# Loads as contiguous DRAM blocks, and both blocks of the first group ahead of Wi, in an eight-core recurrent block

## The chip, the cores and the metric

One Trainium2 chip. The program runs on 8 NeuronCores at once, four on each die. Every core computes one batch entry with the same instructions, and no core waits for another. The metric is the device time in microseconds of the slowest core.

## What is computed

Each core has one x of 1024 tokens by 256 channels. It is normalised over its channels, and two branches of the result are added to it (float32 throughout; H = 384):

```python
xn = _layernorm(x, axis=-1)
# branch 1, a gated linear recurrence
gate = einsum('bsd,hd->bsh', xn, Wg);  u = einsum('bsd,hd->bsh', xn, Wi)
y = causal depthwise conv(u, 4 taps) + conv_b
ig = sigmoid(y @ lru_Wi.T + lru_bi);  rg = sigmoid(y @ lru_Wg.T + lru_bg)
alpha = exp(-8 * softplus(lam) * rg);  beta = sqrt(1 - alpha**2 + 1e-6)
h[t] = alpha[t] * h[t-1] + (beta * ig * y)[t]
a = (gelu(gate) * h) @ Wo.T
# branch 2
xr, xk = mu * xn + (1 - mu) * (xn one token earlier), with mu_r and mu_k
f = sigmoid(xr @ W_r) * (square(relu(xk @ W_k)) @ W_v)
return x + a + f
```

## The kernel before, in words

The 1024 tokens are cut into two groups, A and B, of 512; a group is four tiles of 128 tokens, and two tiles make a half. Each engine has one list of instructions, written out by hand, with semaphores between the lists. Channels stand on the partitions after a transpose on TensorE (PE).

**Loads.** SyncE (SP) issues all loads, in one queue, in this order (lines 261 to 274): tile 0 and tile 1 of group A (128 KB each, in 1 KB rows, one per partition), Wi, tiles 2 and 3 of A in one transfer (256 KB), the small parameters, Wg, W_k, W_r, lru_Wi, lru_Wg, then all of x of group B (512 KB) and W_v and Wo. All weights lie in one DRAM matrix of 128 rows by 6144 columns, and a weight is a range of its columns (`stored`, line 168): for each partition one piece, of 3 KB for Wi and Wg, 2 KB for W_k, W_r and W_v, 3 KB for Wo and 4.5 KB for lru_Wi and lru_Wg, and the pieces of two neighbouring partitions start 24 KB apart. Behind the loads SP waits until group A is normalised (line 277), and then loads the transposed x over it, for the residual.

**The start of group A.** These steps follow one another, each on its engine's list:
- VectorE (DVE) takes the statistics of tiles 0 and 1 (`statistics`, line 667, instructions at L673; each waits for its tile's transfer), then their variance (L679), the reciprocal of the deviation (L686) and the normalised tiles (`normalise`, L689); then the same for tiles 2 and 3.
- ScalarE (ACT, lines 600 to 617) does in this order: the deviation of half 0 (`deviation(0)`, L520); the rounding of Wi to its high part (`round_weight`, L511), which waits for Wi; the high part of the transposed half 0, k = 0 (L527); `deviation(1)`; the high part of half 0, k = 1; the whole of transposed half 0 (`take_xt`, L531); the rounding of Wg; both high parts of half 1 (L527); the whole of half 1; the rounding of lru_Wi; then u (`take_u`, L538 and L539).
- GpSimd (POOL) makes the low part of each weight, raw minus high (`split_weight`, L870), in the order Wi, Wg, lru_Wi, lru_Wg.
- PE does nine warm-up matmuls, the transposes of half 0 (L319), and then `project_u_half(0)`: three matmuls with the high part of Wi for k = 0, three for k = 1, six with the low part (behind POOL), then the transposes of half 1, and after these six matmuls with the low part of x, and half 1 of u (L291).
- DVE goes on with the low part of the transposed x (L696), the difference to the token before (L706), the mixes xk and xr (L713) and the convolution (L734).

Group B's statistics come behind group A's convolution on DVE.

Of the kernel before, what the change touches and what calls it, by code (L numbers as in the profile page):

```python
# [11 lines left out]
P = 128  # L12
T = 512
TT = T // P
HALF = TT // 2
HT = T // 2
GROUPS = 2
A, B = 0, 1
# [30 lines left out]
def packed_columns(WCOL, names):  # L49

    at, out = 0, {}
    for name in names:
        out[name] = at
        at += WCOL[name][1] * WCOL[name][2]
    return out, at


def hawk_rwkv_block(nc: bass.Bass, x: bass.AP, x_t: bass.AP, weights: bass.AP, params: bass.AP, out_t: bass.AP, D, H):
# [8 lines left out]
    KD, KH = D // P, H // P  # L67
# [2 lines left out]
    SPLIT = ("Wi", "Wg", "lru_Wi", "lru_Wg")  # L70
    SCOL, STOTAL = packed_columns(WCOL, SPLIT)
    FCOL, FTOTAL = packed_columns(WCOL, ("W_k", "W_r", "W_v", "Wo"))
    assert x.shape[0] == GROUPS * T and T == 512 and KD == 2 and KH == 3 and D == HT

    x_groups = x.rearrange("(g j p) d -> g p j d", p=P, j=TT)
    xt_groups = x_t.rearrange("(k p) (g t) -> g p k t", p=P, t=T)
    out_groups = out_t.rearrange("(k p) (g t) -> g p k t", p=P, t=T)

    with ExitStack() as ctx:
        def sb(name, shape, dt=F32):  # L80
            return ctx.enter_context(nc.sbuf_tensor(name, shape, dt))

        def sem(name):
            return ctx.enter_context(nc.semaphore(name))

        def sems(name, n):
            return [sem(f"{name}{k}") for k in range(n)]
# [33 lines left out]
        x_in = [sb(f"x_in{g}", [P, TT, D]) for g in range(GROUPS)]  # L121
# [34 lines left out]
        def full(name):  # L156
            _, k, n = WCOL[name]
            return w_full[:, FCOL[name]:FCOL[name] + k * n]
# [5 lines left out]
        def whole(tile, name):  # L164
            _, k, n = WCOL[name]
            return tile[:, SCOL[name]:SCOL[name] + k * n]

        def stored(name):
            at, k, n = WCOL[name]
            return weights[:, at:at + k * n]  # L170

        def pcol(name, k=0, n=1):
            at = PCOL[name][0]
# [13 lines left out]
        half_tiles = [slice(0, HALF), slice(HALF, TT)]  # L187
# [14 lines left out]
        setup_pool = sem("setup_pool")  # L202
        halo_ready = sem("halo_ready")
        xres_loaded = sems("xres_loaded", GROUPS)
        x_loaded = sems("x_loaded", 4)

        stats_ready = sem("stats_ready")
        var_ready = sem("var_ready")
# [51 lines left out]
        @block.sync  # L260
        def _(sp_eng):
            def load_weight(name):
                sp_eng.dma_start(raw[name], stored(name)).then_inc(w_loaded[name], 16)

            for n, tiles in enumerate((slice(0, 1), slice(1, 2), slice(2, 4))):
                if n == 2:
                    load_weight("Wi")
                sp_eng.dma_start(x_in[A][:, tiles, :], x_groups[A][:, tiles, :]).then_inc(x_loaded[n], 16)
            sp_eng.dma_start(par[:, :], params).then_inc(p_loaded, 16)
            for name in ("Wg", "W_k", "W_r", "lru_Wi", "lru_Wg"):  # L270
                load_weight(name)
            sp_eng.dma_start(x_in[B][:, :, :], x_groups[B]).then_inc(x_loaded[3], 16)
            for name in ("W_v", "Wo"):
                load_weight(name)

            for g in range(GROUPS):
                sp_eng.wait_ge(xn_ready, (g + 1) * TT)
                sp_eng.dma_start(x_res[g], xt_groups[g]).then_inc(xres_loaded[g], 16)

            for c in range(KD):  # L280
                sp_eng.wait_ge(outA_ready, c + 1)
                sp_eng.dma_start(out_groups[A][:, c, :], acc[A][:, c, :]).then_inc(out_stored, 16)
            for n, (c, t) in enumerate(end_parts):
                sp_eng.wait_ge(outB_ready, n + 1)
                sp_eng.dma_start(out_groups[B][:, c, t], acc[B][:, c, t]).then_inc(out_stored, 16)
            sp_eng.wait_ge(out_stored, 16 * (KD + len(end_parts)))
# [370 lines left out]
        def _(dve):  # L657
# [8 lines left out]

            def statistics(chunk, g, tiles):
                for j in tiles:
                    if g == A:
                        dve.wait_ge(x_loaded[min(j, 2)], 16)  # L670
                    else:
                        dve.wait_ge(x_loaded[3], 16)
                    e = V.bn_stats(stats[:, j, :], x_in[g][:, j, :])  # L673
                e.then_inc(stats_ready, 1)

# [118 lines left out]
            V.memset(u[:, :, 0:HALO], 0.0).then_inc(halo_ready, 1)  # L794
            first, second, every = range(0, HALF), range(HALF, TT), range(TT)
            statistics(0, A, first)
            variance(0, first)
            normalise(0, A, first)
            statistics(1, A, second)
            variance(1, second)  # L800
            normalise(1, A, second)
# [11 lines left out]
            convolve(A)  # L813
            dve.wait_ge(xt_ready, XT_STEP[2])
            statistics(2, B, every)
            variance(2, every)
            dve.wait_ge(var_ready, 3)
# [146 lines left out]
```

## Time and profile before

| | us |
|---|---|
| median of 3 runs (lowest, highest) | 93.70 (92.96, 93.88) |
| the profiled execution, its own time | 94.64 |
| its span, slowest core (core 1) | 92.9 |
| spans of the 8 cores | 89.6, 92.9, 91.0, 91.8, 90.9, 92.4, 92.2, 91.8 |
| mean granted TensorE clock, core 0, core 1 | 0.981, 0.945 |
| busy on core 1: PE, DVE, ACT, POOL | 82.1, 69.8, 53.8, 31.4 |

The span runs from the first to the last instruction of one core; the time of the execution is 1.7 us longer. Starts are counted from the start of the core's span. An entry in square brackets is the idle time of the engine ahead of the instruction, and what ended it. PE is TensorE's matmul and PEld its weight load; an engine name with a q is its sequencer, so SPq is the queue that issues the DMAs.

### The profile page before, as it was taken

To read this page: it belongs to the slowest core of one execution; us is meant where nothing else is said; L and a number is where in the kernel's file an instruction comes from. 1 tells how busy PE (TensorE), PEld (TensorE's weight loads), DVE (VectorE), ACT (ScalarE), POOL (GpSimd) and SP (SyncE) were. 2 spreads that over 40 slices of the span, in tenths; PEclk is the share of its full clock that TensorE was granted. 3 is DMA by queue.
4 is the path that set the end of the run, shared out by engine and by line. 5 is a ranking of instruction groups with operands and counts; after the bars stand their busy time and mean duration, and the time that the engine had idled before them with its cause. 6 is when DMAs were issued, how large, how long until landed. Compare 5 with 4: busy or idle time off the path is not lost.

```text
span 92.9 us, 923 instructions; the slowest of 8 cores (89.6 to 92.9 us)
## 1 busy us (share of the span) xinstructions
PE 82.1 (88%) x304; PEld 56.5 (61%) x304; DVE 69.8 (75%) x104; ACT 53.8 (58%) x75; POOL 31.4 (34%) x40
## 2 busy tenths in 40 slices
PE   3941479999999999999999999999999999997950
PEld 3930379988544788888864784448864478741410
DVE  0260489999999997919923299999997877899960
ACT  6012275469946796185149999999209999410000
POOL 3000717560000089879840002920000870067000
PEclk9997555599999999999999999999999999999999
DMA  1979999840000000060000000000000000200035
GB/s 45 126 145 262 318 323 308 324 185 3 0 0 7 4 0 0 9 217 0 0 0 4 0 7 0 0 0 0 0 0 0 0 0 0 113 0 0 0 134 205
DMA packets 3652, 6.36 MB, mean 68 GB/s; under 512 B 448, under 2 KB 1728, under 8 KB 3648
## 3 DMA queue, kind: packets, MB, share of 16 engines
q1 hardware_dynamic: 3648, 6.31, 23.2%
q8 instruction: 2, 0.03, 0.2%
q14 instruction: 2, 0.02, 0.1%
HBM read 5.26 MB, written 1.05 MB: 68 GB/s over the span
## 4 chain that ended last, share of the span: by engine, by line
DVE 39%; ACT 17%; POOL 13%; DMA 9%; issue 8%; PE 7%; POOLq 2%; SPq 1%; DVEq 0%; ACTq 0%
DVE y L734 13%; DMA x_in<-x 9%; PE psA L291 5%; POOL sp L886 4%; DVE xk L713 4%; ACT alpha L582 3%; ACT L596 3%; DVE hb L833 3%; DVE std L818 2%; DVE y_hi L742 2%; DVE y_lo L746 2%; DVE stats L673 2%; POOL sp L887 2%; ACT a L576 2%; PE psB L291 2%
## 5 line engine op out<-in xcount | busy, mean ns | idle before, releaser
L734 DVE SCALAR_TENSOR_TENSOR y<-u,par,y 128x512 f32<-128x512 f32 x18 | 14.7, 859 | 5.2 <-ACT y L539 5.2
L870 POOL TENSOR_TENSOR w_lo<-hb,w_hi 128x768 fp32r<-128x768 f32 (+1 forms) x3 | 6.8, 2261 | 22.7 <-ACT w_hi L511 22.7
L291 PE MATMUL psA<-xt_hi,w_hi 128*128 128x256 f32 (+1 forms) x18 | 6.2, 448 | 4.0 <-ACT xt_hi L527 4.0
L291 PE MATMUL psA<-z,w_full 128*128 128x512 f32 x18 | 8.6, 603 | 0.7 <-POOL z L921 0.7
L673 DVE BATCH_NORM_STATS2 stats<-x_in 128x6 f32<-128x256 f32 x8 | 3.0, 417 | 7.2 <-DMA x_in<-x 7.2
L596 ACT ACT_TABLE_LOAD x6 | 7.7, 1283 | 0.8 <-PEq L956 0.7
L917 POOL TENSOR_TENSOR a<-alpha 128x512 f32<-128x512 f32 x3 | 4.1, 1366 | 11.0 <-ACT alpha L582 11.0
L291 PE MATMUL psC<-ksq,w_full 128*128 128x512 f32 x16 | 7.2, 592 | 0.0
L291 PEld LDWEIGHTS psA<-xt_hi,w_hi 128*128 128x128 f32 x18 | 4.0, 278 | 5.0 <-ACT w_hi L511 3.0
L576 ACT ACTIVATE a<-psA,half_bg 128x512 f32<-128x512 f32 x6 | 3.9, 689 | 5.0 <-DVE hb L833 4.1
L914 POOL TENSOR_TENSOR acc<-acc,x_in 128x1024 f32<-128x1024 f32 x1 | 3.5, 3457 | 9.9 <-DVE acc L774 9.9
L291 PE MATMUL psB<-y_hi,w_hi 128*128 128x512 f32 x18 | 6.7, 436 | 0.0
L582 ACT ACTIVATE alpha<-a,half_c 128x512 f32<-128x512 f32 x6 | 4.8, 813 | 3.1 <-POOL full_c L893 3.1
L291 PE MATMUL psA<-y_hi,w_hi 128*128 128x512 f32 x18 | 6.4, 418 | 0.0
L291 PEld LDWEIGHTS psA<-z,w_full 128*128 128x128 f32 x18 | 3.2, 189 | 5.1 <-issue 2.9
L291 PE MATMUL psB<-y_hi,w_lo 128*128 128x512 f32 x18 | 5.9, 391 | 0.0
L291 PE MATMUL psA<-y_hi,w_lo 128*128 128x512 f32 x18 | 5.9, 390 | 0.0
L853 DVE TENSOR_TENSOR_SCAN hb<-alpha,hb 128x512 f32<-128x512 f32 x3 | 5.6, 1875 | 0.1
L921 POOL TENSOR_TENSOR z<-z,hb 128x512 f32<-128x512 f32 x2 | 3.2, 1594 | 6.5 <-DVE hb L853 6.5
L713 DVE SCALAR_TENSOR_TENSOR xk<-xr,par,xt 128x512 f32<-128x512 f32 x4 | 5.1, 1319 | 0.1
L291 PE MATMUL psB<-ident 128*128 128x128 f32 x18 | 3.8, 398 | 1.5 <-POOL minus_half L899 1.5
L571 ACT ACTIVATE hb<-psB,half_bi 128x512 f32<-128x512 f32 x6 | 3.9, 684 | 2.0 <-PE psB L291 2.0
(112 smaller groups left out, 197.7 us busy)
## 6 DMA issues: line engine op xcount, KB each, us to landing
x_in<-x_t SPq DMA_DIRECT2D x2, 512.0 KB, 6.3
hb<-weights SPq DMA_DIRECT2D x2, 384.0 KB, 7.8
out_t<-acc SPq DMA_DIRECT2D x3, 256.0 KB, 2.1
a<-weights SPq DMA_DIRECT2D x1, 576.0 KB, 8.4
hb<-weights SPq DMA_DIRECT2D x1, 576.0 KB, 9.2
w_full<-weights SPq DMA_DIRECT2D x2, 256.0 KB, 8.7
x_in<-x SPq DMA_DIRECT2D x1, 512.0 KB, 11.0
w_full<-weights SPq DMA_DIRECT2D x1, 384.0 KB, 10.9
```

What stands on the lines that cost most here:

```text
L291: return nc.tensor.matmul(dst, lhs, rhs, start=start, stop=stop)
L571: nc.scalar.activation(hb[g][:, c, :], ig_psum[g][:, c, :], ACT.Tanh, scale=0.5, bias=half_bi[:, c:c + 1]).then_inc(ig_taken[c], 1)
L576: nc.scalar.activation(a2[:, c, :], rg_psum[g][:, c, :], ACT.Tanh, scale=0.5, bias=half_bg[:, c:c + 1]).then_inc(rg_taken[c], 1)
L582: e = nc.scalar.activation(alpha[:, c, :], a2[:, c, :], ACT.Exp, scale=half_c[:, c:c + 1], bias=half_c[:, c:c + 1])
L596: nc.scalar.activation(table_probe[:, 1 + n:2 + n], table_probe[:, 0:1], function)
L673: e = V.bn_stats(stats[:, j, :], x_in[g][:, j, :])
L713: e = V.scalar_tensor_tensor(out=dst[:, k, :], in0=xr[:, k, :], scalar=pcol(mu, k), in1=xt[:, k, before], op0=ALU.mult, op1=ALU.add)
L734: V.scalar_tensor_tensor(out=y[:, c, :], in0=u[:, c, at:at + T], scalar=pcol("conv_w", c * TAPS + n), in1=y[:, c, :], op0=ALU.mult, op1=AL ...
L853: V.tensor_tensor_scan(hb[B][:, c, :], alpha[:, c, :], hb[B][:, c, :], hb[A][:, c, T - 1:T], ALU.mult, ALU.add).then_inc(hB_ready[c], 1)
L870: G.tensor_tensor(whole(w_lo, name), raw[name], whole(w_hi, name).bitcast(F32), ALU.subtract).then_inc(w_lo_ready[name], 1)
L886: after(G.tensor_scalar(sp[:, 6, :], sp[:, 6, :], 1.0 / (2 * n + 1), None, ALU.add))
L917: G.tensor_tensor(a2[:, c, :], alpha[:, c, :], alpha[:, c, :], ALU.mult).then_inc(a2_ready[c], 1)
```

## The change

The host lays the inputs out otherwise, and the order of the loads changes.
- x comes as four blocks of two tiles. In a block partition p holds its row of both tiles side by side: 2 KB for each partition, 256 KB without a gap in DRAM.
- Each weight matrix is a block by itself. The pieces for the partitions keep their size and follow one another without a gap.
- Group A is loaded in two transfers of 256 KB, ahead of Wi, and the statistics of a tile wait for its block. Group B is loaded in two transfers as well.

The SBUF side, the compute instructions and their order on every engine stay as they are, as do the transposed x, the parameters and the output.

```diff
-    x_groups = x.rearrange("(g j p) d -> g p j d", p=P, j=TT)
+    x_halves = x.rearrange("b p (j d) -> b p j d", j=HALF)
...
         def stored(name):
             at, k, n = WCOL[name]
-            return weights[:, at:at + k * n]
+            return weights[P * at:P * (at + k * n)].rearrange("(p c) -> p c", p=P)
...
-        x_loaded = sems("x_loaded", 4)
+        x_loaded = [sems(f"x_loaded{g}_", 2) for g in range(GROUPS)]
...
-            for n, tiles in enumerate((slice(0, 1), slice(1, 2), slice(2, 4))):
-                if n == 2:
-                    load_weight("Wi")
-                sp_eng.dma_start(x_in[A][:, tiles, :], x_groups[A][:, tiles, :]).then_inc(x_loaded[n], 16)
+            def load_x(g, n):
+                sp_eng.dma_start(x_in[g][:, half_tiles[n], :], x_halves[2 * g + n]).then_inc(x_loaded[g][n], 16)
+
+            load_x(A, 0)
+            load_x(A, 1)
+            load_weight("Wi")
             sp_eng.dma_start(par[:, :], params).then_inc(p_loaded, 16)
             for name in ("Wg", "W_k", "W_r", "lru_Wi", "lru_Wg"):
                 load_weight(name)
-            sp_eng.dma_start(x_in[B][:, :, :], x_groups[B]).then_inc(x_loaded[3], 16)
+            load_x(B, 0)
+            load_x(B, 1)
             for name in ("W_v", "Wo"):
                 load_weight(name)
...
                 for j in tiles:
-                    if g == A:
-                        dve.wait_ge(x_loaded[min(j, 2)], 16)
-                    else:
-                        dve.wait_ge(x_loaded[3], 16)
+                    dve.wait_ge(x_loaded[g][j // HALF], 16)
                     e = V.bn_stats(stats[:, j, :], x_in[g][:, j, :])
...
+    def by_half(a):
+
+        return np.ascontiguousarray(a.reshape(-1, HALF, P, D).transpose(0, 2, 1, 3).reshape(-1, P, HALF * D))
...
-        "weights": np.ascontiguousarray(np.concatenate([by_input(matrices[n]) for n in wcol], axis=1)),
+        "weights": np.concatenate([by_input(matrices[n]).ravel() for n in wcol]),
```

## Rows read from the trace of the kernel before

**Rows 1.** Chain that ended last, core 1, in order of time: start us, us, what
```profile
2.09 8.42 DMA x_in<-x
10.53 0.76 DVE stats L673 x2
...
11.60 0.29 ACT std L520
11.89 0.28 ACT xt_hi L527
12.22 2.29 PE psA L291 x9
14.51 0.87 PE psB L319 x4
15.40 0.38 ACT xt_hi L527
...
31.56 1.32 DVE stats L673 x4
```

**Rows 2.** Timeline of core 1, start: start us, us, instruction, idle time and its end
```profile
0.73 0.85 SPq L268 DMA_DIRECT2D x_in<-x  x2
1.62 0.42 SPq L263 DMA_DIRECT2D hb<-weights  x1
2.09 0.43 SPq L268 DMA_DIRECT2D x_in<-x  x1
...
4.50 0.43 DVE L673 BATCH_NORM_STATS2 stats<-x_in 128x6 f32<-128x256 f32 x1 [0.44 <-DMA x_in<-x]
...
8.76 0.84 ACT L511 ACTIVATE w_hi<-hb 128x768 fp32r<-128x768 f32 x1 [3.22 <-DMA hb<-weights]
...
9.76 1.81 POOL L870 TENSOR_TENSOR w_lo<-hb,w_hi 128x768 fp32r<-128x768 f32 x1 [8.14 <-ACT w_hi L511]
...
13.02 1.48 PE L291 MATMUL psA<-xt_hi,w_lo 128*128 128x256 f32 x6
...
13.47 2.30 POOL L870 TENSOR_TENSOR w_lo<-hb,w_hi 128x768 fp32r<-128x768 f32 x1 [1.90 <-ACT w_hi L511]
...
14.97 0.81 ACT L527 ACTIVATE xt_hi<-psB 128x256 fp32r<-128x256 f32 x2 [1.58 <-PE psB L319]
```

**Rows 3.** Timeline of core 0: half 1 of x, Wg, high part of half 1
```profile
8.34 0.75 DVE L673 BATCH_NORM_STATS2 stats<-x_in 128x6 f32<-128x256 f32 x2 [2.67 <-DMA x_in<-x]
...
11.39 0.84 ACT L511 ACTIVATE w_hi<-hb 128x768 fp32r<-128x768 f32 x1 [0.93 <-DMA hb<-weights]
...
12.78 0.79 ACT L527 ACTIVATE xt_hi<-psB 128x256 fp32r<-128x256 f32 x2 [0.54 <-PE psB L319]
```

**Rows 4.** Cores: span and mean granted clock
```profile
core 0: 89.6 us, clock 0.981
core 1: 92.9 us, clock 0.945
```

**Rows 5.** Windows of 1 us, core 1: busy of each engine, PEclk, DMA share, GB/s
```profile
2.00:3.00 1.00, 1.00 (x7) 1.00 (x7) 0.00 (x0) 0.21 (x2) 0.00 (x0) 1.00 1.30 285
3.00:4.00 1.00, 1.00 (x6) 1.00 (x6) 0.36 (x1) 0.00 (x0) 0.00 (x0) 1.00 1.19 92
4.00:5.00 1.00, 1.00 (x8) 1.00 (x7) 0.53 (x3) 0.00 (x0) 0.00 (x0) 1.00 0.39 52
5.00:6.00 1.00, 0.29 (x3) 0.10 (x1) 0.60 (x4) 0.29 (x1) 0.00 (x0) 1.00 0.68 104
...
9.00:10.00 1.00, 0.00 (x0) 0.01 (x1) 0.00 (x0) 0.88 (x2) 0.24 (x1) 0.50 0.97 285
10.00:11.00 1.00, 0.98 (x3) 0.70 (x3) 0.47 (x2) 0.00 (x0) 1.00 (x1) 0.50 1.05 321
```

More of the change, by code:

```diff
@@ L72, in hawk_rwkv_block @@
     FCOL, FTOTAL = packed_columns(WCOL, ("W_k", "W_r", "W_v", "Wo"))
-    assert x.shape[0] == GROUPS * T and T == 512 and KD == 2 and KH == 3 and D == HT
-    x_groups = x.rearrange("(g j p) d -> g p j d", p=P, j=TT)
+    assert x.shape == (GROUPS * TT // HALF, P, HALF * D) and T == 512 and KD == 2 and KH == 3 and D == HT
+    x_halves = x.rearrange("b p (j d) -> b p j d", j=HALF)
     xt_groups = x_t.rearrange("(k p) (g t) -> g p k t", p=P, t=T)
@@ L956 @@
     nc = bacc.Bacc("TRN2", target_bir_lowering=False, num_devices=N)
-    shapes = {"x": (S, D), "x_t": (D, S), **{n: a.shape for n, a in shared.items()}}
+    shapes = {"x": (S // P // HALF, P, HALF * D), "x_t": (D, S), **{n: a.shape for n, a in shared.items()}}
     args = [nc.dram_tensor(n, shape, F32, kind="ExternalInput").ap() for n, shape in shapes.items()]
@@ L960 @@
     hawk_rwkv_block(nc, *args, D, H)
-    inputs = [{"x": np.ascontiguousarray(x[n]), "x_t": np.ascontiguousarray(x[n].T), **shared} for n in range(N)]
+    inputs = [{"x": by_half(x[n]), "x_t": np.ascontiguousarray(x[n].T), **shared} for n in range(N)]
     r = run_bass_kernel_spmd(nc, inputs, core_ids=list(range(N)))
```

## The prediction

> **What bounds the kernel now.** I read the chain that ended last first. Its first piece is not work but a transfer: from 2.09 us to 10.51 us it is the load of tiles 2 and 3 of group A, and everything behind it follows without a gap, through DVE, ACT and PE, to group B's statistics at 31.56 [rows 1]. So the start is bound by the loads. The second view is the timeline of the start. SP issues tiles 0 and 1 from 0.73, Wi at 1.62, and tiles 2 and 3 only at 2.09. DVE has the second tile at 4.50, ACT has Wi at 8.76 (it sat idle 3.22 us for it), and DVE has tiles 2 and 3 at 10.53 [rows 1, 2]. So tiles 2 and 3 arrive 1.8 us behind Wi.
>
> The third view is another core, to see whether a later arrival really moves the end. On core 1 the high part of half 1 starts on ACT at 14.97, 4.44 us after tiles 2 and 3 [rows 1, 2]; on core 0 it starts at 12.78, and 12.78 - 8.34 is again 4.44 [rows 3]. Call this start T. The span minus T is 92.9 - 14.97 = 77.9 on core 1 and 89.6 - 12.78 = 76.8 on core 0 [rows 2 to 4]. Two cores whose loads differ by 2.2 us have a rest that is equal within 1.1 us. I take it that T passes through to the end one for one. The 1.1 us may be a gain of a clock that recovers earlier (mean clock 0.981 against 0.945 [rows 4]); it stays in the range.
>
> The fourth view is how the loads run. In microsecond 2 to 3, when the two contiguous x tiles are all that is wanted, the queue moves 285 GB/s. In the next three, when Wi's pieces come in, it moves 92, 52 and 104, and from 9 to 11 it is at 285 and 321 [rows 5]. From 3 to 4 the DMA engines are as occupied as from 10 to 11 (share 1.19 against 1.05) and move less than a third of the bytes. So something in this phase makes a packet take long. Either it is the address pattern, 128 pieces 24 KB apart, or it is the phase itself, when all cores start; no row separates them, as Wi and this phase coincide.
>
> **The change, part by part.** The time is formed as T = the later of two arrivals plus its own chain.
>
> By x: T = arrival of tiles 2 and 3 + 4.44, as now.
>
> By Wi: ACT rounds Wi first and has `deviation(1)` behind it, so an early x gains nothing beyond Wi. POOL starts 9.76 - 8.76 = 1.00 us after Wi and takes 1.81, so the low part is there at Wi + 2.81. PE's six passes with it come next, and from their start to T it is 14.97 - 13.02 = 1.95 [rows 2]. That gives T = Wi + 4.8. On core 1 today this would be 13.5, 1.4 us under the 14.97 that x sets; this 1.4 is all that moving x ahead could give if Wi stayed where it is. The term has two bounds. POOL's second split took 2.30, beside work of DVE [rows 2]; normalising half 1 will now fall beside the first, so up to Wi + 5.3. And PE ran at half clock here (PEclk 0.50 from 9 to 11, the 1.2 GHz level, after it had little to do from 5 us on [rows 5]); at full clock the 1.95 could halve, so down to Wi + 3.8. I take 4.8, since POOL gates either way.
>
> *Order.* Wi is still the third issue, so still at 1.62; now 512 KB stand ahead of it instead of 256. Tiles 2 and 3 are issued at about 1.15 instead of 2.09 and have no Wi ahead. Their arrival is then that of the first 512 KB: about 1.8 us at 285 GB/s from 2.1, plus the time from the last byte to the waiting engine, under 1.5 us going by the second tile's 4.50 [rows 2, 5]. That is 4 to 6 us, T by x at most 10.5: off the path. The one semaphore for tiles 0 and 1 delays tile 0 by less than a microsecond; half 0 is then ready some 2.5 us behind the block, before Wi. Hidden by the wait for Wi. Wi takes over as the late one. With unchanged transfer rates it is delayed in one of two ways: by 256 KB at 285 GB/s, 0.9 us, so it comes at 9.7 [rows 2, 5]; or it takes the place that tiles 2 and 3 had, since the same 896 KB have to pass, so 10.5. T is then 14.5 to 15.3 against 14.97: minus 0.5 to plus 0.3 us. The order alone is worth about nothing.
>
> *Contiguity of the weights.* This decides. Wi's arrival after lies between two bounds: 10.5 (nothing gained), and 896 KB at the 285 GB/s of contiguous tiles, 3.1 us from 2.1, plus 0.5 for completion: 5.7 [rows 5]. The 285 row is the only one of contiguous data alone at the start, and it speaks for the low end. Against it, x itself was contiguous and tiles 2 and 3 still took 8.42 us [rows 1]; though they were queued behind and among Wi's pieces. I take 7.6, some six tenths of the way down. T = 7.6 + 4.8 = 12.4, so 14.97 - 12.4 = 2.6 us earlier; I call it 2.5.
>
> The Trainium skill speaks against this step: "DMA: Bandwidth & Descriptors", section "Latency and other measured facts", says that a row pitch slows a copy only at large powers of two, while at 512 KiB the full rate was still measured; the pitch of 24 KB here would then cost nothing. By that rule Wi comes at 9.7 to 10.5 and the change is a null, which is the first rival below. The trace does not decide: strided weights do run at 321 GB/s later, but 52 to 104 first [rows 5].
>
> *Larger x rows and fewer packets*: 2 KB pieces in place of 1 KB, half as many. Half of x at 285 GB/s is 1.8 us in all, so a gain of a tenth on it would be 0.2 us; inside the range. *Group B in two transfers*: one more issue, about 0.43 us of SP like its neighbours [rows 2], in front of W_v and Wo. Group B is first read at 31.56 [rows 1], far behind its loading; hidden. *The issue of the transposed x* moves up with the normalising of half 1; its transfer only feeds the late residual.
>
> *What is late next.* Wg is rounded by ACT ahead of half 1's high part. On core 0 it came at 11.39 and T was 1.39 later, though 0.54 of that was a wait for PE, so T is at least Wg + 0.85 = 12.2 if Wg came no earlier than today [rows 3]. That is just below my 12.4. If Wi is much earlier, Wg must be too.
>
> *Sum.* Core 1: span 92.9 - 2.5 = 90.4; the execution 94.64 - 2.5 = 92.1. The profiled execution is 0.94 above the median of 93.7, so the median goes to 91.2.
>
> **The rivals.**
> 1. Null: the slow phase belongs to the start, or to Wi's first accesses, not to the layout. For it: tiles 2 and 3, contiguous, suffered like Wi, and the skill's rule. Against: the 285 GB/s of the two tiles just before. T moves by -0.5 to +0.3: 93.2 to 94.0, say 93.6.
> 2. All gained: the stalls go with the stride. Wi at 5.7, T = 10.5 if Wg is early as well: 4.5 us less, 89.2. For it: the same 285. Against: 8 cores load together, and 321 GB/s with a start at 285 is the best that these windows show.
> 3. Slower: a contiguous block puts all 16 DMA engines of a core on one small stretch of memory, so that they get in each other's way, and Wi, which is now behind all of x and gates everything, pays. It decides from the point where Wi arrives later than 14.97 - 4.8 = 10.2 us; by over 1% at 11.1. If the mean of 83 GB/s of microseconds 3 to 6 held from the start, Wi would come at 2.1 + 896/83 = 12.9, T at 17.7, and the time at 96.4. Against it: the two tiles ran at 285 as one contiguous stretch [rows 5].
> 4. Wi comes at 7.6, but half of the gain is lost behind it: Wg stays at 11.4 or later, or POOL's split meets DVE and costs the 0.5 above. Gain 1.2, time 92.5. The one-for-one rest of cores 0 and 1 speaks against it.
>
> **How the numbers follow.** Forecast (91.2) 0.40; null 0.27; all gained 0.18; slower 0.10; half lost 0.05. About 1%, 0.94 us, is what a measurement of this kernel tells from no change. Faster by over 1% (below 92.8): the 0.40 nearly whole, 0.18, and small parts of null and half lost, less what the forecast loses at its upper end: 0.58. Slower (above 94.6): the 0.10 and 0.02 of the null: 0.12. The same: 0.30. The forecast's own range is Wi from 6.4 to 8.8, 90.0 to 92.4. The range for 8 in 10 goes from 89.2, the middle of the all-gained case, to 94.2, above the null; some 0.09 lie below and 0.11 above.
>
> **What would show it.** In the profile after: tiles 2 and 3 reach DVE by 6 us; the chain's first piece is Wi's load, no longer x; ACT's rounding of Wi starts at 7.6 (6.4 to 8.8); the high part of half 1 starts 4.8 (3.8 to 5.3) behind it; the span minus T stays 76.8 to 77.9; the windows from 3 to 6 us show well over 83 GB/s on average. If Wi comes at 9.7 or later with the same dip, the contiguity did nothing and the null holds. If Wi is early and the span minus T grows, a later gate took the gain. If Wi is later than 10.2, rival 3 is at work.

## The result, and the profile after

Over 20 executions of each, before takes 93.73 us and the changed kernel 92.96 us (medians). The ratio is 0.988, with a 95% interval of 0.985 to 0.991, a gain of 1.2%, 1.15 us, where 2.5 us were forecast. Every ratio leaves out the executions in which a die runs at a far lower clock (here 102 us and more) and those more than 1.5% above the fastest of their kernel: 10 of the 20 of the changed kernel count, and with all 17 under 100 us the ratio would be 0.991, a gain of 0.8 us. The time lies inside the range, but less than half of the forecast gain was there. The profiled execution took 92.44 us, 2.2 us less than that of before.

The chain that ended last, of the kernel after, core 5 (the slowest, span 90.6 us), in order of time: start us, us, what. It answers to [rows 1].

```profile
1.62 5.30 DMA hb<-weights
...
6.95 0.84 ACT w_hi L514
...
8.48 0.60 DVE xn L689
9.08 0.76 issue
9.84 1.96 DVE xn L689
...
11.84 1.13 PE psB L322 x4
```

The first piece is now Wi's load, as forecast, and it ends at 6.92, not at 10.51 as the load of x did. But between the reciprocal of half 1's deviation (L686, at 8.28) and the transposes of half 1 (L322) stand 3.3 us of normalising and waiting. The timeline of the same core shows whose they are. It answers to [rows 2].

```profile
4.00 0.75 DVE L673 BATCH_NORM_STATS2 stats<-x_in 128x6 f32<-128x256 f32 x2 [3.10 <-DMA x_in<-x]
...
5.60 0.74 DVE L689 TENSOR_SCALAR xn<-x_in,mean_var,rstd 128x256 f32<-128x256 f32 x2
...
6.95 0.84 ACT L514 ACTIVATE w_hi<-hb 128x768 fp32r<-128x768 f32 x1 [1.58 <-DMA hb<-weights]
...
7.95 3.69 POOL L870 TENSOR_TENSOR w_lo<-hb,w_hi 128x768 fp32r<-128x768 f32 x2 [6.33 <-ACT w_hi L514]
...
8.48 3.30 DVE L689 TENSOR_SCALAR xn<-x_in,mean_var,rstd 128x256 f32<-128x256 f32 x2
...
8.89 0.85 ACT L514 ACTIVATE w_hi<-hb 128x768 fp32r<-128x768 f32 x1
...
12.56 0.81 ACT L530 ACTIVATE xt_hi<-psB 128x256 fp32r<-128x256 f32 x2 [2.83 <-PE psB L322]
```

The two tiles of half 0 are normalised in 0.74 us; the same two instructions for half 1 take 3.30. They lie beside POOL's splits of Wi and Wg (7.95 to 11.64) and end 0.14 us behind them. So the start of the high part of half 1, T in the prediction, is 12.56, 5.6 us behind Wi instead of 4.8. In the forecast's terms: Wi early, and the chain behind it longer.

The other seven cores of this profile are milder. Core 7:

```profile
8.48 1.82 POOL L870 TENSOR_TENSOR w_lo<-hb,w_hi 128x768 fp32r<-128x768 f32 x1 [6.87 <-ACT w_hi L514]
...
9.02 1.75 DVE L689 TENSOR_SCALAR xn<-x_in,mean_var,rstd 128x256 f32<-128x256 f32 x2
...
10.21 0.84 ACT L514 ACTIVATE w_hi<-hb 128x768 fp32r<-128x768 f32 x1 [0.66 <-DMA hb<-weights]
```

Here Wg came later, POOL paused between its two splits, and the normalising waited for the first one only: 1.75 us, and T at most 5.0 behind Wi. In three profiles of the changed kernel 9 of the 24 cores have the 3.30 (3.35 on one): just those on which ACT rounds Wg 2.0 us or less behind Wi, so that the splits follow one another directly. The core with the latest T is one of them in each profile.

Windows of 1 us of core 5 (busy of each engine, PEclk, DMA share, GB/s) answer to [rows 5].

```profile
4.00:5.00 1.00, 1.00 (x7) 1.00 (x6) 0.96 (x4) 0.00 (x0) 0.00 (x0) 1.00 1.21 296
5.00:6.00 1.00, 0.72 (x4) 0.43 (x2) 0.60 (x4) 0.30 (x1) 0.00 (x0) 1.00 0.81 79
6.00:7.00 1.00, 0.61 (x4) 0.42 (x4) 1.00 (x4) 0.05 (x1) 0.00 (x0) 1.00 0.87 263
```

On this core the slow stretch lasts one microsecond (79 GB/s) where it was three (92, 52, 104), and it comes later, behind the larger x. It has not gone: with contiguous weights there is still a slow stretch when Wi follows x.

### The profile page after: what moved, and what is told of

It reads as the page before. It is cut to its first block, busy times and chain, and to the rows that moved or that the text cites. A ratio compares the mean times of both kernels' runs of the same rounds, so it can differ in the third digit from the quotient of the medians.

```text
span 90.6 us, 923 instructions; the slowest of 8 cores (88.4 to 90.6 us)
## 1 busy us (share of the span) xinstructions
PE 82.4 (91%) x304; PEld 56.4 (62%) x304; DVE 70.7 (78%) x104; ACT 53.7 (59%) x75; POOL 31.0 (34%) x40
## 4 chain that ended last, share of the span: by engine, by line
DVE 42%; ACT 18%; POOL 13%; issue 9%; DMA 6%; PE 5%; POOLq 2%; SPq 1%; DVEq 0%; ACTq 0%
DVE y L734 14%; DMA hb<-weights 6%; POOL sp L886 5%; DVE xk L713 4%; ACT alpha L585 4%; ACT L599 3%; DVE xn L689 3%; DVE std L818 3%; DVE hb L833 3%; DVE y_hi L742 2%; DVE y_lo L746 2%; PE psA L294 2%; POOL sp L887 2%; ACT a L579 2%; PE psB L294 2%
## 5 line engine op out<-in xcount | busy, mean ns | idle before, releaser
L870 POOL TENSOR_TENSOR w_lo<-hb,w_hi 128x768 fp32r<-128x768 f32 (+1 forms) x3 | 6.3, 2102 | 19.3 <-ACT w_hi L514 19.2
L294 PE MATMUL psA<-xt_hi,w_hi 128*128 128x256 f32 (+1 forms) x18 | 5.2, 393 | 1.2 <-ACT xt_hi L530 1.2
L294 PE MATMUL psA<-xt_hi,w_lo 128*128 128x256 f32 (+1 forms) x18 | 5.3, 406 | 0.6 <-POOL w_lo L870 0.6
L689 DVE TENSOR_SCALAR xn<-x_in,mean_var,rstd 128x256 f32<-128x256 f32 x8 | 5.4, 732 | 0.6 <-POOL rstd L910 0.5
```

Source lines behind the costliest of these rows:

```text
L294: return nc.tensor.matmul(dst, lhs, rhs, start=start, stop=stop)
L689: e = V.tensor_scalar(xn[:, j, :], x_in[g][:, j, :], mean_var[:, j, 0:1], rstd[:, j:j + 1], ALU.subtract, ALU.mult)
L870: G.tensor_tensor(whole(w_lo, name), raw[name], whole(w_hi, name).bitcast(F32), ALU.subtract).then_inc(w_lo_ready[name], 1)
```

## The experiments

Eighteen runs were made, of fourteen kernels (some twice), on several chips; each ratio is to the kernel before on the same chip. In the table Wi and T are means over the eight cores of one profile: the start of ACT's rounding of Wi, and of the high part of half 1. Where a line has two profiles, the ratio is that of the second run, as the first gave none.

| kernel | Wi, us | T, us | ratio (95%) |
|---|---|---|---|
| before, profile of the prediction | 8.17 | 14.08 | |
| before, two more profiles | 7.78 and 8.22 | 13.63 and 13.92 | 1.001 (0.998 to 1.004) |
| changed, first profile | 7.15 | 12.09 | 0.988 (0.985 to 0.991) |
| changed, two more | 7.18 and 7.44 | 12.57 and 12.66 | 0.990 (0.984 to 0.996) |
| order alone, two profiles | 8.88 and 8.80 | 14.42 and 14.38 | 1.010 (1.007 to 1.013) |
| contiguous weights alone, two | 6.49 and 6.74 | 12.52 and 12.07 | 0.982 (0.977 to 0.988) |
| deviation of half 1 ahead of Wi | 7.51 | 12.40 | 0.978 (0.973 to 0.982) |
| splits of Wi, Wg on DVE | 7.32 | 11.52 | 0.970 (0.964 to 0.976) |

### The two parts of the change

**Order alone**: layouts of before, both halves of x ahead of Wi.

```diff
-            for n, tiles in enumerate((slice(0, 1), slice(1, 2), slice(2, 4))):
-                if n == 2:
-                    load_weight("Wi")
+            for n, tiles in enumerate(half_tiles):
                 sp_eng.dma_start(x_in[A][:, tiles, :], x_groups[A][:, tiles, :]).then_inc(x_loaded[n], 16)
+            load_weight("Wi")
```

**Contiguous weights alone**: order and x of before.

```diff
-            return weights[:, at:at + k * n]
+            return weights[P * at:P * (at + k * n)].rearrange("(p c) -> p c", p=P)
```

Both ran first in a group that gave profiles but no ratio, and were repeated in another. Expected of the order, first and second time:

> The old layout of x and of the weights (1 KB rows, weights 24 KB apart), but both halves of group A ahead of Wi. If contiguity makes the gain: Wi arrives at 9 to 10.5 us, the time is that of before within 0.5 us, ratio 0.995 to 1.005. If the order makes it: Wi at 7.5 or earlier, ratio 0.988.

> The order alone, once more, since its first timing had too few undisturbed runs of before beside it. Its first profile had Wi at 7.9 to 9.9 us and the high part of half 1 5.6 us behind it. Theory: the order alone costs, ratio 1.002 to 1.010. Against it: 0.99.

Expected of the contiguous weights:

> Old order and old x, each weight matrix a contiguous block. If contiguity makes the gain: Wi arrives at about 6.5 us and tiles 2 and 3, behind it, at about 7.5, so that the high part of half 1 starts at 12 and the ratio is 0.985 to 0.990. If the order makes it: tiles 2 and 3 stay at 9 to 10.5 and the ratio is 0.995 to 1.005.

> The contiguous weights alone, once more. Its first profile had Wi at 6.1 to 6.9 us and the high part of half 1 at 12.0 to 12.9. Theory: all of the gain of the change is in this part, ratio 0.98 to 0.99, and moving x ahead on top adds nothing (within 0.003 of the changed kernel). Against it: the order adds to it, and this part alone gives 0.993 or more.

Measured: 1.010 for the order, 0.982 for the contiguous weights, and 0.990 for the changed kernel in the same group. The two parts, +0.9 and -1.7 us, add up to nearly the whole (-0.9 in this group). The theory for the second is right and more than right: the contiguity is the whole gain, and the order on top of it costs about 0.7 us (the two intervals, 0.977 to 0.988 and 0.984 to 0.996, overlap a little; alone, the order's loss is clear). The number of packets (3652 on core 1) and their sizes are the same with and without the contiguous weights, so the layout's gain does not come from other packets. The first expectation of the contiguous weights had tiles 2 and 3 at 7.5; they came at 8.1 and 7.9 in the mean of the two profiles. On core 2 of the second they came at 8.31, and T at 12.75 is again 4.44 behind, so x still gates there.

The slow stretch is there without the pitch as well: from 3 to 4 us the eight cores move 34 to 74 GB/s with contiguous weights alone (68 to 124 before). What differs is how soon it ends: from 5 to 6 us they move 182 to 301, against 104 to 201 before.

Why the order costs shows in two timelines, in that of the order's second profile, core 1:

```profile
9.56 0.84 ACT L510 ACTIVATE w_hi<-hb 128x768 fp32r<-128x768 f32 x1 [4.75 <-DMA hb<-weights]
10.56 3.68 POOL L869 TENSOR_TENSOR w_lo<-hb,w_hi 128x768 fp32r<-128x768 f32 x2 [8.95 <-ACT w_hi L510]
11.10 3.29 DVE L688 TENSOR_SCALAR xn<-x_in,mean_var,rstd 128x256 f32<-128x256 f32 x2
```

and in that of the contiguous weights alone, second profile, core 2:

```profile
8.31 0.75 DVE L673 BATCH_NORM_STATS2 stats<-x_in 128x6 f32<-128x256 f32 x2 [1.96 <-DMA x_in<-x]
9.91 0.73 DVE L689 TENSOR_SCALAR xn<-x_in,mean_var,rstd 128x256 f32<-128x256 f32 x2
10.74 0.85 ACT L511 ACTIVATE w_hi<-hb 128x768 fp32r<-128x768 f32 x1 [0.31 <-DMA hb<-weights]
```

Wi comes 0.6 to 0.8 us later (8.8 against 8.1 with the old layout, 7.3 against 6.6 with the new, in the mean of all profiles). And with x first, everything that waits for Wi starts at one time: POOL's splits meet DVE's normalising. With the order alone the normalising takes 3.3 us on 15 of the 16 cores of the two profiles. In the old order it falls in the gap between the splits and takes 0.73 us.

**The same kernels again**, for the spread of profiles:

> The kernel before, unchanged, for a second profiled execution. Theory A (the profiled execution of before had unusually late loads, and the typical gain is half of what two profiles show): Wi and tiles 2 and 3 arrive earlier than in the first profile, tiles 2 and 3 at 8.5 to 10 us on the slowest core instead of 10.5, span near 92.0. Theory B (the loads are always like that, and the typical kernel after is slower than its profile): the same 10.5 and 92.9 again. Ratio 1.00.

> The changed kernel, unchanged, for a second profiled execution. Theory A: Wi arrives at 6.2 to 7.5 us again, slowest span near 90.7. Theory B: Wi arrives later than in the first profile on the slowest core, 8 us or more, slowest span 91.5 or more. Ratio to before 0.988.

> The changed kernel, unchanged, as the yardstick of this group. Ratio to before 0.98 to 0.99; the high part of half 1 starts 5.0 to 5.7 us behind Wi on the slowest cores.

> The kernel before, a third profile. If the first profile was a late draw: the high part of half 1 starts at a mean over the cores below 14.1 us, near 13.6, and the slowest span is near 92. Otherwise 14.1 and 92.9 again.

Of the first repetition of before only the start is used. Theory A holds for the mean over the cores and not for the slowest core. For before the mean T was 13.6 and 13.9, against 14.1; but the latest arrival of tiles 2 and 3 was 10.21 and 10.69, against 10.53, and the latest T 14.65 and 15.13, against 14.97. The slowest span was 92.2 (third profile), against 92.9. For the changed kernel the slowest spans were 90.7 and 91.7, against 90.6, and the latest T 13.50 and 13.65, against 12.56. So it is mainly the first profile after that was an early draw. The mean T falls by 1.4 us over three profiles each (13.9 to 12.4), close to the 1.15 us of the time, and not by the 2.0 of the first pair.

### What lengthens the chain behind Wi

**Deviation of half 1 ahead of Wi's rounding.**

```diff
             deviation(0)
+            deviation(1)
             round_weight("Wi")
             take_xt_high(0, half_tokens[0], 0)
-            deviation(1)
```

> The changed kernel with ACT's deviation of half 1 ahead of the rounding of Wi, so that DVE normalises half 1 before POOL starts to split Wi. If DVE's normalising is held up by POOL's splits (the theory for the 5.0 to 5.7 us between Wi and the high part of half 1): the two tiles of half 1 are normalised in 0.73 us instead of up to 3.35, the high part starts Wi + 4.8 on every core, and the time falls by 0.3 to 0.8 us against the changed kernel. If it is something else (PE's clock, PE's order): Wi + 5.0 to 5.7 again and no change.

The normalising of half 1 takes 0.74 us again on every core and lies ahead of the splits. T is Wi + 4.9 in the mean (4.65 to 4.99), not the + 4.8 on every core; the changed kernel has + 5.2 over three profiles. Five of the eight cores have the two splits one straight behind the other here too (4.05 us for both), and T only 4.8 to 5.0 behind Wi, where this meant 5.6 in the changed kernel: so it is the wait of the normalising that made the 5.6. The ratio is 0.978, about 1% under the changed kernel's on other chips (0.988, 0.990). The profile does not show that 1%: as Wi came a little later (7.5 against 7.3), the mean T is 12.4 in both, and the mean span 89.9 against 90.0.

**Splits of Wi and Wg on DVE.** POOL's two instructions go; DVE gets them, behind the variance of half 1 and behind the small setup instructions.

```diff
             variance(1, second)
+            split_weight("Wi")
...
+            split_weight("Wg")
             split_xt(1, half_tokens[1])
...
-            split_weight("Wi")
-            split_weight("Wg")
             split_weight("lru_Wi")
```

> The changed kernel with the splits of Wi and Wg on DVE instead of POOL (two instructions of DVE more, some 0.9 us each). Theory C (POOL's splits hold up DVE's elementwise work while both run, which is what made the chain behind Wi 5.0 to 5.7 us and not 4.8, and gives back part of the gain later): the normalising of half 1 takes 0.73 us again, the high part starts Wi + 4.8 or less, and in spite of 1.8 us more work on DVE the time is 0.5 to 1.2 us below the changed kernel. Against it (DVE is the bound and POOL costs it nothing): the time is 0.5 to 1.5 us above the changed kernel.

The ratio is 0.970, 1.9 us under the changed kernel of the same group (0.990) and more than was expected, though DVE has more to do. Its timeline, core 0:

```profile
8.07 0.96 DVE L672 TENSOR_TENSOR w_lo<-hb,w_hi 128x768 fp32r<-128x768 f32 x1 [0.74 <-ACT w_hi L514]
...
9.14 0.73 DVE L694 TENSOR_SCALAR xn<-x_in,mean_var,rstd 128x256 f32<-128x256 f32 x2
...
11.65 0.81 ACT L530 ACTIVATE xt_hi<-psB 128x256 fp32r<-128x256 f32 x2 [0.62 <-PE psB L322]
...
14.32 3.92 DVE L718 SCALAR_TENSOR_TENSOR xk<-xr,par,xt 128x512 f32<-128x512 f32 x2
15.01 2.68 POOL L877 TENSOR_TENSOR w_lo<-a,w_hi 128x1152 fp32r<-128x1152 f32 x1 [13.39 <-ACT w_hi L514]
```

The split of Wi takes 0.96 us on DVE, where POOL takes 1.81 [rows 2], and the normalising its 0.73. T is Wi + 4.45 here, + 4.2 in the mean. So two things shorten the chain, the faster split and the normalising that no longer waits. T falls by 1.1 us against the changed kernel of the group (11.5 from 12.7, means); the other 0.8 is gained behind it. What is left is the split of lru_Wi, beside which the mixes take 3.92 us. So DVE's elementwise work does not run beside POOL's splits: it waits for them. The Trainium skill states this ("SBUF — State Buffer", section "Who interferes with whom"): DVE and GpSimd have a pair of ports in common, which one of them holds for a whole instruction while the other blocks. The trace agrees: 3.30 us for 0.74, ended with POOL's.

**The same two splits on DVE, with the old order and contiguous weights.**

> The old order of the loads and the old x, contiguous weights, and the splits of Wi and Wg on DVE. If the order is worth nothing even when the chain behind Wi is short: ratio 0.968 to 0.980, about that of the same edit on the changed kernel. If x ahead pays once the chain is short: 0.980 or more.

0.984 (0.980 to 0.989), no gain over the contiguous weights alone (0.982). T is 12.9 in the mean and stands 4.44 us behind tiles 2 and 3 on all eight cores, as in the kernel before: x gates it, and here x came at 8.5 in the mean. The split of Wi also stands behind the statistics of half 1 on DVE, which wait for these tiles. So x ahead is worth something once POOL is out of the way (0.970 against 0.984, on different chips), with the split in this place; another place was not tried.

**Split of lru_Wi on DVE too**, behind the mixes.

> The changed kernel with the splits of Wi, Wg and lru_Wi on DVE, no other edit. By the count of DVE the mixes xk fall from 3.7 to 1.4 us and the split adds 1.25: 1.0 us less than with two splits moved, ratio 0.958 to 0.965. If PE is the bound there: 0.970 as with two.

The ratio is 0.972 (0.968 to 0.977): the count of DVE is right, and the gain isn't there. On core 2 the mixes xk take 1.42 us and the split 1.35. The time is lost again at group B's deviation, core 0:

```profile
28.58 0.17 DVE L826 TENSOR_SCALAR std<-mean_var 128x4 f32<-128x4 f32 x1
28.62 2.68 POOL L878 TENSOR_TENSOR w_lo<-hb,w_hi 128x1152 fp32r<-128x1152 f32 x1 [27.00 <-ACT w_hi L514]
...
31.24 1.06 POOL L915 TENSOR_TENSOR rstd<-std,minus_half 128x4 f32<-128x4 f32 x1
```

DVE is ready at 28.75, but POOL first splits lru_Wg. ACT rounds it behind the tanh of branch 2 (L563), for which it waits for PE. A wait at this place stood in the chains of before and after too: the deviation took DVE 2.2 us there (core 1 of before) and 2.4 (core 5 of after). That this is the next bound is read from the timeline; no run moved this split.

### Starting still earlier

**Transposes of half 1 ahead of Wi's matmuls**, on PE, with ACT's steps for it ahead of Wi.

```diff
             deviation(0)
-            round_weight("Wi")
             take_xt_high(0, half_tokens[0], 0)
-            deviation(1)
             take_xt_high(0, half_tokens[0], 1)
+            deviation(1)
+            round_weight("Wi")
...
             transpose_half(0)
-            project_u_half(0, lambda: transpose_half(1))
+            transpose_half(1)
+            project_u_half(0)
```

> The changed kernel with half 1 taken wholly ahead: ACT does both high parts of half 0 and the deviation of half 1 before it rounds Wi, and PE transposes half 1 before the first matmuls with Wi. Theory P (the high part of half 1 sets the end one for one): it starts at 9.5 to 10.5 us instead of 12.3, and the time falls by 1.8 to 2.5 us against the changed kernel. Theory Q (PE's work behind Wi is a second path close to it, so what is gained by x passes only until PE is the bound): the high part starts as early, but the span behind it grows and the time falls by 0.3 to 1.0 us only.

T falls from 12.4 to 9.3 us in the mean, and the ratio is only 0.972 (0.966 to 0.977). Against the changed kernel's 0.988 that is 1.5 us, between theory Q (0.3 to 1.0) and theory P (1.8 to 2.5). The span behind T grew, as theory Q said, from 77.5 to 80.0 in the mean, but what takes it first is not PE. Core 3, DVE and POOL:

```profile
9.38 2.01 DVE L697 TENSOR_TENSOR xt_lo<-xt,xt_hi 128x512 fp32r<-128x512 f32 x1 [1.10 <-ACT xt L535]
...
11.19 1.89 POOL L871 TENSOR_TENSOR w_lo<-hb,w_hi 128x768 fp32r<-128x768 f32 x1 [0.35 <-ACT w_hi L515]
11.31 2.31 DVE L707 TENSOR_TENSOR xr<-xt 128x512 f32<-128x512 f32 x1
...
13.88 0.68 DVE L697 TENSOR_TENSOR xt_lo<-xt,xt_hi 128x512 fp32r<-128x512 f32 x1
14.48 0.69 DVE L707 TENSOR_TENSOR xr<-xt 128x512 f32<-128x512 f32 x1
15.20 3.71 DVE L714 SCALAR_TENSOR_TENSOR xk<-xr,par,xt 128x512 f32<-128x512 f32 x2
```

Both DVE steps take 0.7 us when POOL is silent, and 2.0 and 2.3 beside it. The mixes start at 15.2 here, 15.6 in the mean, as if T had not moved (15.2 in the changed kernel).

**Five more identity matmuls** between the transposes of half 0 and Wi, to keep PE's clock up, on the changed kernel and on the one just shown:

> The changed kernel with five more matmuls of the identity (some 2.3 us of PE) between the transposes of half 0 and the first matmuls with Wi. If the fall of PE's clock to 0.50 at 8 to 10 us costs time: fewer cores have a mean clock of 0.96, and the time falls by 0.5 to 1.0 us. If the clock only costs time off the path: the clock rises and the time stays within 0.3 us.

> Both edits, the transposes of half 1 ahead of Wi and the five matmuls between the two transposes. Theory P: as with the transposes alone. Theory Q: PE is the bound after the reordering, so the clock counts more, and this is 0.5 to 1.0 us faster than either alone, 2 % or more faster than before.

On the changed kernel: 0.985 (0.980 to 0.991), six cores at a mean clock of 0.98 to 1.00, but two at 0.963 and 92 us; no gain that can be told from the changed kernel's own ratio. The two are among the three cores of this profile whose normalising took the 3.30 us (T at 13.7 and 13.9), so the late ones are late by the splits. With the transposes ahead: 0.967 (0.962 to 0.972), but three of its seven executions took 94 us or more, so I don't recommend it.

**All of it together**, with two and with three splits on DVE, and the first once more without the extra matmuls:

> The changed kernel with the splits of Wi and Wg on DVE, the transposes of half 1 ahead of Wi's matmuls, and the five matmuls that fill PE. If DVE beside POOL is what swallowed the early start of half 1 (the high part at 9.3, the mixes still at 15): the mixes start at 13 to 14 and the ratio is 0.955 to 0.965. If Wi itself is the bound after the splits moved: no better than 0.970.

> As the one before, with the split of lru_Wi on DVE too, behind the mixes. The mixes xk take 1.4 us instead of 3.7, the split adds 1.25 to DVE: 1.0 us less in all, ratio 0.945 to 0.958. Against it: PE waits for the low part of lru_Wi or is the bound itself, and nothing is gained.

> The transposes of half 1 ahead of Wi's matmuls and the splits of Wi and Wg on DVE, but without the five extra matmuls. If the extra matmuls brought the low clock: all cores have a mean clock of 0.96 or more, the slowest span is near 88.5, ratio 0.955 to 0.968. If the early start itself did: four cores at 0.84 and 98 us again.

In the first the mixes start at 13.3 to 13.8, as expected. Four of its cores have spans of 87.8 in the mean, where the splits on DVE alone have 88.4. The other four have 98.5, at a lower clock. Of the first kernel, cores and their mean clock:

```profile
core 1: 88.0 us, clock 0.999
core 2: 98.4 us, clock 0.835
```

and core 2 in windows (busy, PEclk, DMA share, GB/s):

```profile
0.00:12.00 12.00, 9.21 (x61) 8.79 (x62) 7.11 (x24) 5.72 (x12) 0.84 (x10) 1.00 0.85 215
...
20.00:60.00 40.00, 40.00 (x129) 27.20 (x128) 33.21 (x54) 25.59 (x33) 14.60 (x22) 0.81 0.04 14
```

The medians are 100.6, 100.8 and 100.3 us. All 13 executions of the first two kernels took 100.2 us or more, so they give no ratio that could be set beside the others. Of the third, six of eight were above 100 us, so the extra matmuls are not needed for it, and two took 91.3 and 91.4: 0.972 (0.966 to 0.979). That misses the expected 0.955 to 0.968 and is no better than the splits on DVE alone (0.970), though the mixes start at 13.4 instead of 14.1 in the mean. What takes this back stays open.

Whether the denser start brings the low clock is open: the 28 executions of before beside these three kernels all took under 95 us, but in its second run, on the same chip as the third, the kernel before took 103.7 us or more in all eight executions, with cores at 0.81 to 0.85.

## Why the prediction was half right

- **The loads bound the start; the time follows T one for one.** Right within its spread. The chain begins with Wi. The span minus T lies between 76.6 and 78.4 us on the 46 cores of the six profiles of before and after whose clock stayed up, and over these cores a microsecond of T makes 0.87 us of span. Where T was moved far ahead alone (9.3) it no longer holds: DVE beside POOL takes it back.
- **Contiguity decides, Wi at 7.6.** Right: 6.2 to 7.5 on the eight cores, 8.0 at most in three profiles, and alone it gives 0.982. The null falls, and so does the slower case. The prediction set against it the Trainium skill ("DMA: Bandwidth & Descriptors", section "Latency and other measured facts"), where a row pitch of 512 KiB still ran at about the full rate and only larger ones were slow, and read this as a rule by which 24 KB costs nothing. That reading did not hold at this start: with the pitch removed and nothing else changed, Wi came 1.4 us earlier (6.6 against 8.1, means). The low bound, 5.7, took 0.5 us for completion, for which no run has a figure; the earliest Wi of the three profiles was 6.2.
- **The order is worth about nothing (-0.5 to +0.3).** Wrong by size and, alone, beyond its bound: +0.9 us. The sum had Wi's delay, but not what meets when all wait for Wi.
- **T = Wi + 4.8, at most + 5.3.** This is the step that failed. The cores with the latest T in the three profiles of the changed kernel had Wi at 6.95, 7.83 and 8.04, 7.6 in the mean, just as forecast; but T was 5.61, 5.67 and 5.61 behind it. The upper bound was made from a slower split on POOL, while the price is on DVE, whose normalising waited for two splits: 3.30 us in place of 0.74. On the cores where it waited for one split, T was at most 5.0 behind Wi, and there the term was near right. Moving the normalising ahead of the splits brought the chain to 4.9, and moving the splits to DVE gained 2%. Rival 4 named this meeting, though it priced it as a slower split, at 92.5 us, and gave it 0.05; 93.73 x 0.988 = 92.6 was measured.
- **From the profile to the median.** The forecast subtracted the whole fall of the latest T from the median. Over three profiles each the latest T fell from 14.9 to 13.2 us (means), 1.7 in place of 2.6. The step above makes 0.8 of the 1.35 us that were missing; the rest, between 1.7 and the 1.15 of the time, is not separated. That the first pair of profiled executions differs by 2.2 us, close to the 2.5, is luck of the draw: the later profiles of the changed kernel had their latest T 0.9 to 1.1 us later.
- **Wg and group B's two transfers**: no wait for either ended anything in the chains read. But Wg acts by way of POOL: where it came close behind Wi, the two splits ran as one. The x blocks were there by 4.0 and 6.3 us on core 5, near the 6 that were forecast (the second is DVE's own start, behind half 0).

## What to carry to other kernels

Give each operand of a first load its own contiguous block; here this made the whole gain, 1.8% alone, and moving the transfers in the queue, as it stood, a loss. Before an arrival is moved, list what else is set off by the arrival that then gates, and on which engines: two instructions that used to fall into each other's gaps may now meet, and here DVE's elementwise instructions waited for POOL's splits to end. A forecast for the slowest of eight cores should rest on more than one profile and ask on which cores the late case arises: the 5.6 us stood on 9 of 24 cores, and on the latest one each time.

The version to take is the changed kernel with the splits of Wi and Wg on DVE: 0.970 (0.964 to 0.976; 0.972 with all of its six executions counted).

## What the runs showed of the hardware that was not expected

- In the profiles of the last three kernels two or four of the eight cores had a granted clock of 0.81 from 14 us to the end, always as neighbours (2 and 3, 6 and 7; 0 and 1, 6 and 7; 4 and 5), while the other cores, on the same die too, stayed at 0.98 to 1.00. The second profile of before shows it as well (6 and 7, 102 us against 90 to 92). What sets it off is open.
- A slow stretch at the start of the weights' load is there with a contiguous layout too (79 GB/s for a microsecond between 296 and 263 in the changed kernel; 34 to 74 on all cores with the contiguous weights alone). What causes it stays open; with the pitch gone it was shorter, not shallower.
- DVE's `tensor_scalar` with a single tensor input waited for POOL (3.30 us in place of 0.74) just as the two-input instructions did (2.01 and 2.31 in place of 0.7).
